# A graph layer with routing: norm statistics combined for sixteen graphs at once, running counts from a ninth rank block, weights from two exponentials

### Which function is being tuned?

```python
def _layernorm(x, axis=-1, eps=1e-05):
    m = jnp.mean(x, axis=axis, keepdims=True)
    v = jnp.var(x, axis=axis, keepdims=True)
    return (x - m) / jnp.sqrt(v + eps)

# x: (128, 128, 128) = graphs, nodes, features; adj: (128, 128)
# graph layer, x = x + gnn(_layernorm(x), adj, W, a):
    Wh = jnp.einsum('bnf,fo->bno', h, W)
    a1, a2 = (a[:Fout, 0], a[Fout:, 0])
    e = (Wh @ a1)[:, :, None] + (Wh @ a2)[:, None, :]
    e = jnp.where(e >= 0, e, 0.2 * e)
    e = jnp.where(adj_matrix[None] == 0, -jnp.inf, e)
    h_prime = jnp.einsum('bij,bjo->bio', jax.nn.softmax(e, axis=-1), Wh)
# expert layer, x = x + ffn(_layernorm(x), ...), 8 experts, H = 512:
    logits = xt @ Wr + br
    top_p, top_idx = jax.lax.top_k(jax.nn.softmax(logits, axis=-1), 2)
    weights = top_p / top_p.sum(axis=-1, keepdims=True)
    xn = (xt - mu) * jax.lax.rsqrt(var + LN_EPS)      # a second norm
    xe = xn[None, :, :] * ln_g[:, None, :] + ln_b[:, None, :]
    h = jax.nn.gelu(jnp.einsum('end,edh->enh', xe, W1) + b1[:, None, :], approximate=False)
    y = jnp.einsum('enh,ehd->end', h, W2) + b2[:, None, :]
    out = (weights[:, :, None] * <y of the token's two experts>).sum(axis=1)
```

### What was edited?

The mean and variance of a row are no longer joined by one aggregation instruction a graph: the two halves that the statistics instruction leaves (counts 1 and 4, sums 2 and 5) are combined for both norms and eight graphs each in wide operations, ahead of the inverse root. Scale and shift are kept in two alternating copies. Running counts: the one-hot tile gets a ninth, empty block, so that the ranks' last block is the group's count, which is added to a float row `base` on VectorE; `taken` and its matmul go, as does the count matmul at the end. The two weights are 1/(1+exp(g)) and 1/(1+exp(-g)) of a gap g whose sign says which expert comes first; the row numbers are written by GpSimd.

```diff
                 pe.wait_ge(both_ok, j + 1)
                 nc.tensor.matmul(rank_m, tri[:], hot[:], start=True, stop=False)
-                for s in range(1, OCT):
-                    nc.tensor.matmul(rank_m[:, s * 2 * E:], ones[:], hot[:, 0:OCT - s], start=False, stop=False)
-                nc.tensor.matmul(rank_m.rearrange("p (b l) -> p b l", l=2 * E), ones[:],
-                                 taken[:].rearrange("p l e -> p (l e)").unsqueeze(1).to_broadcast([P, OCT, 2 * E]),
-                                 start=False, stop=True).then_inc(rank_ps, 1)
+                for s in range(1, OCT + 1):
+                    last = nc.tensor.matmul(rank_m[:, s * 2 * E:], ones[:], hot[:, 0:OCT + 1 - s], start=False,
+                                            stop=(s == OCT))
+                last.then_inc(rank_ps, 1)
...
             def act_gap(act, j):
                 act.wait_ge(gap_ok, j + 1)
-                nc.scalar.activation(egap[:], gap[:], ACT.Exp).then_inc(egap_ok, 1)
-
-            def act_norm1(act, j):
-                act.wait_ge(root1_ok, 2 * j + 2)
+                for l, sign_of in enumerate((1.0, -1.0)):
...
-                                                scale=root2[:, b - HALF:b - HALF + 1])
+                                                bias=shift[r][:, 1, b:b + 1], scale=root[r][:, 2, b:b + 1])
                 last.then_inc(xh2_ok, 1)
 
+            def pool_ids(pool, j):
+                if j >= NS:
+                    pool.wait_ge(scattered[j % NS], 16 * OCT * (j // NS))
+                nc.gpsimd.iota(stage[j % NS][:, :, ID:ID + 1].bitcast(I32), pattern=[[N, OCT], [1, 1]], base=j * OCT * N,
+                               channel_multiplier=1).then_inc(id_ok, 1)
+
...
                     last.then_inc(h_read, 1)
 
-            def dve_moments2(dve, j):
+            def dve_moments2(dve, j, r):
                 chain = Chain(dve, moment2_step)
                 for h in range(2):
                     dve.wait_ge(h_read, 2 * j + h + 1)
                     for b in graphs(h):
-                        chain.mark(nc.vector.bn_stats(bn2[:, b, :], x1_of(j, b)))
-                for b in range(OCT):
-                    dve.wait_ge(moment2_step, b + 1)
-                    last = nc.vector.bn_aggr(mv2[:, b, :], bn2[:, b, :])
...
                 chain.mark(last)
 
             def dve_moments1(dve, j, r):
-                chain = Chain(dve, moment1_step)
                 dve.wait_ge(tok_in[j % TOKR], 16 * (j // TOKR + 1))
                 for b in range(OCT):
-                    chain.mark(nc.vector.bn_stats(bn[:, b, :], tok_of(j, b)))
+                    ins = nc.vector.bn_stats(bn[r][:, 0, b, :], tok_of(j, b))
+                    if b == OCT - 1:
+                        ins.then_inc(moment1_step, 1)
                     yield True
-                for b in range(OCT):
-                    dve.wait_ge(moment1_step, b + 1)
-                    last = nc.vector.bn_aggr(mv[r][:, b, :], bn[:, b, :])
-                    if b < OCT - 1:
-                        yield True
-                chain.mark(last)
+            def dve_roots(dve, one, two, r):
+
+
+                chain = Chain(dve, root_step)
+                n = slice(0 if one is not None else 1, 2 if two is not None else 1)
+                m = slice(n.start, 3 if two is not None else 1)
+                if one is not None:
+                    dve.wait_ge(moment1_step, one + 1)
+                if two is not None:
+                    dve.wait_ge(moment2_step, 1)
+                even, odd = bn[r][:, n, :, 1], bn[r][:, n, :, 4]
+                chain.mark(nc.vector.tensor_tensor(apart[:, n, :], even, odd, ALU.subtract))
+                yield True
+                nc.vector.tensor_tensor(mean[r][:, n, :], even, odd, ALU.add)
+                yield True
+                chain.mark(nc.vector.tensor_tensor(within2[:, n, :], bn[r][:, n, :, 2], bn[r][:, n, :, 5], ALU.add))
                 yield True
                 chain.follow()
-
-            def dve_roots(dve, one, r_one, two):
-
-
-                chain = Chain(dve, root_step)
-                if one is not None:
-                    chain.mark(nc.vector.tensor_scalar(var[:, 0, :], mv[r_one][:, :, 1], EPS, None, ALU.add))
+                chain.mark(nc.vector.scalar_tensor_tensor(apart[:, n, :], apart[:, n, :], 0.25, apart[:, n, :],
+                                                          ALU.mult, ALU.mult))
+                yield True
+                chain.follow()
+                chain.mark(nc.vector.scalar_tensor_tensor(vari[:, n, :], within2[:, n, :], 1.0 / D, apart[:, n, :],
+                                                          ALU.mult, ALU.add))
+                yield True
+                chain.follow()
+                if two is not None:
+
+
+                    nc.vector.tensor_scalar(var[:, 2, :], vari[:, 1, :], 1.0 + EPS, EPS * EPS, ALU.mult, ALU.add)
                     yield True
-                if two is not None:
-                    dve.wait_ge(moment2_step, OCT + 1)
-
-
-                    chain.mark(nc.vector.tensor_scalar(var[:, 1, :], mv2[:, :, 1], EPS, None, ALU.add))
+                chain.mark(nc.vector.tensor_scalar(var[:, n, :], vari[:, n, :], EPS, None, ALU.add))
+                yield True
+                chain.follow()
+
+                if one is not None and one >= 2:
+                    dve.wait_ge(xn_ok, 2 * one - 2)
+                if two is not None and two >= 2:
+                    dve.wait_ge(xh2_ok, two - 1)
+                chain.mark(nc.vector.tensor_scalar(seed[:, m, :].bitcast(I32), var[:, m, :].bitcast(I32),
+                                                   -0.5, ROOT_SEED, ALU.mult, ALU.add))
+                yield True
+                src, dst = seed, root[r]
+                for _ in range(3):
+                    chain.follow()
+                    chain.mark(nc.vector.tensor_tensor(tiny[:, m, :], src[:, m, :], src[:, m, :], ALU.mult))
                     yield True
                     chain.follow()
-                    chain.mark(nc.vector.scalar_tensor_tensor(var[:, 2, :], var[:, 1, :], EPS, mv2[:, :, 1],
-                                                              ALU.mult, ALU.add))
-                    yield True
-                n = slice(0 if one is not None else 1, 3 if two is not None else 1)
-                chain.follow()
-
-                chain.mark(nc.vector.tensor_scalar(seed[:, n, :].bitcast(I32), var[:, n, :].bitcast(I32),
-                                                   -0.5, ROOT_SEED, ALU.mult, ALU.add))
-                yield True
-
-                src, dst = seed, root
-                for _ in range(3):
-                    chain.follow()
-                    chain.mark(nc.vector.tensor_tensor(tiny[:, n, :], src[:, n, :], src[:, n, :], ALU.mult))
-                    yield True
-                    chain.follow()
-                    chain.mark(nc.vector.scalar_tensor_tensor(tiny[:, n, :], tiny[:, n, :], -0.5, var[:, n, :],
+                    chain.mark(nc.vector.scalar_tensor_tensor(tiny[:, m, :], tiny[:, m, :], -0.5, var[:, m, :],
                                                               ALU.mult, ALU.mult))
                     yield True
                     chain.follow()
-                    chain.mark(nc.vector.scalar_tensor_tensor(dst[:, n, :], tiny[:, n, :], 1.5, src[:, n, :],
+                    chain.mark(nc.vector.scalar_tensor_tensor(dst[:, m, :], tiny[:, m, :], 1.5, src[:, m, :],
                                                               ALU.add, ALU.mult))
                     yield True
                     src, dst = dst, src
                 chain.follow()
-                if two is not None:
-
-                    chain.mark(nc.vector.tensor_tensor(tiny[:, 0, :], var[:, 2, :], src[:, 2, :], ALU.mult))
-                    yield True
                 if one is not None:
-                    if one >= 1:
-                        dve.wait_ge(xn_ok, 2 * one)
-                    nc.vector.tensor_copy(root1[:], src[:, 0, :]).then_inc(root1_ok, 1)
-                    yield True
-                    nc.vector.scalar_tensor_tensor(shift1[:], mv[r_one][:, :, 0], -1.0, src[:, 0, :],
+                    if one >= 2:
+                        dve.wait_ge(xn_ok, 2 * one - 2)
+                    nc.vector.scalar_tensor_tensor(shift[r][:, 0, :], mean[r][:, 0, :], -0.5, root[r][:, 0, :],
                                                    ALU.mult, ALU.mult).then_inc(root1_ok, 1)
                     yield True
                 if two is not None:
-                    if two >= 1:
-                        dve.wait_ge(xh2_ok, two)
-                    nc.vector.tensor_copy(root2[:], src[:, 2, HALF:]).then_inc(root2_ok, 1)
+                    if two >= 2:
+                        dve.wait_ge(xh2_ok, two - 1)
+                    nc.vector.scalar_tensor_tensor(shift[r][:, 1, :], mean[r][:, 1, :], -0.5, root[r][:, 2, :],
```

(158 more changed lines are left out.)

1 line of the change is left out of this document (removed).

### What did one profiled run look like?

The page is one execution under the profiler, slowest core; times in us unless marked ns, Lnnn a source line. Parts: engine busy times, 40 slices in busy tenths (PEclk is TensorE's granted clock), DMA queues, the critical chain, the costliest instruction groups (busy, mean ns, idle before and its releaser), DMA issues.

```text
span 874.8 us, 19477 instructions
## 1 busy us (share of the span) xinstructions
PE 723.1 (83%) x4114; PEld 601.6 (69%) x4114; DVE 704.4 (81%) x2835; ACT 576.5 (66%) x1220; POOL 435.2 (50%) x447
## 2 busy tenths in 40 slices
PE   2887877787785460799999999999999999999990
PEld 1666766676675460588888888877888888888870
DVE  5689999999999890488888888877788878878870
ACT  2677767766775220577777777777777777777760
POOL 0004543453454613055655656666666657666663
PEclk9999999999997555799999999999999999999995
DMA  8612232421121286455674776788666556455320
GB/s 209 201 38 74 98 123 74 135 75 61 51 82 66 80 265 215 126 161 178 224 232 163 229 253 187 252 273 285 216 221 207 173 165 218 130 183 154 113 70 17
DMA packets 98785, 137.29 MB, mean 157 GB/s; under 512 B 11349, under 2 KB 79503, under 8 KB 98720
## 3 DMA queue, kind: packets, MB, share of 16 engines
q1 hardware_dynamic: 78944, 93.60, 34.6%
q0 software_dynamic: 18304, 42.39, 13.7%
q10 hardware_dynamic: 1472, 0.60, 0.3%
HBM read 53.19 MB, written 55.57 MB: 124 GB/s over the span
## 4 chain that ended last, share of the span: by engine, by line
PE 44%; issue 4%; SPq 4%; DMA 3%; POOL 3%; DVE 3%; ACT 1%; ACTq 0%; POOLq 0%; DVEq 0%
PE ps_l L1123 19%; PE ps_l L1135 18%; PE ps_x L1112 3%; PE ps_y L1144 3%; POOL out L1210 1%; SPq L1240 1%; DMA xs<-first_rows 1%; DVE hs L1192 1%; DMA second_rows<-xs 1%; SPq L1239 1%; POOL first_rows L111 1%; SPq L106 1%; DVE xs L1202 1%; DVE hs L1184 1%; DMA xs<-second_rows 1%
## 5 line engine op out<-in xcount | busy, mean ns | idle before, releaser
L1123 PE MATMUL ps_l<-xT,w1c 128*128 128x512 f32 x912 | 244.3, 403 | 2.1 <-DVE xT L1177 1.5
L111 POOL DMA_INDIRECT first_rows<-stage x128 | 126.3, 987 | 218.9 <-DVE stage L772 155.7
L1135 PE MATMUL ps_l<-hs,w2c 128*128 128x512 f32 x912 | 229.3, 400 | 0.0
L1192 DVE TENSOR_TENSOR hs<-hf,hs 128x512 fp32r<-128x512 f32 x304 | 211.0, 700 | 10.3 <-ACT hs L1164 2.2
L1216 POOL DMA_INDIRECT second_rows<-xs x152 | 152.7, 1005 | 121.2 <-DVE xs L1202 84.3
L1157 ACT ACTIVATE hf<-ps_l,bias 128x512 f32<-128x512 f32 x304 | 195.1, 689 | 21.8 <-DVE hs L1192 10.5
L1210 POOL DMA_INDIRECT out<-xs x152 | 154.2, 1015 | 87.8 <-DVE xs L1202 48.9
L1123 PEld LDWEIGHTS ps_l<-xT,w1c 128*128 128x128 f32 x912 | 166.9, 190 | 36.1 <-issue 2.9
L1135 PEld LDWEIGHTS ps_l<-hs,w2c 128*128 128x128 f32 x912 | 166.0, 189 | 32.6
L1184 DVE CAST hs<-hf 128x512 fp32r<-128x512 f32 x152 | 78.6, 517 | 76.7 <-ACT hf L1157 74.2
L1170 ACT ACTIVATE yT<-ps_l,bias 128x512 f32<-128x512 f32 x76 | 52.4, 690 | 99.9 <-PE ps_l L1135 99.9
(11 more groups left out here) (157 smaller groups left out, 999.2 us busy)
## 6 DMA issues: line engine op xcount, KB each, us to landing
xs<-first_rows SPq DMA_DIRECT2D x38, 520.0 KB, 4.0
xs<-second_rows SPq DMA_DIRECT2D x38, 516.0 KB, 3.9
w1c<-w1s SPq DMA_DIRECT2D x31, 512.0 KB
w2c<-w2s SPq DMA_DIRECT2D x31, 512.0 KB, 3.0
tok<-in_x SPq DMA_DIRECT2D x15, 512.0 KB, 5.0
first_rows<-zeros SPq DMA_DIRECT2D x8, 520.0 KB, 4.3
second_rows<-zeros SPq DMA_DIRECT2D x8, 516.0 KB, 5.7
second_rows<-xs POOLq DMA_INDIRECT x152
```

The source lines that it names most:

```text
L111: nc.gpsimd.indirect_dma_start(out=firsts_dram, out_offset=bass.IndirectOffsetOnAxis(ap=stage[r][:, b, SLOT1:SLOT1 + 1].bitcast(I32), axis=0),
L1123: last = nc.tensor.matmul(ps_l1[c][:], w1c[r][:, a, c * P:(c + 1) * P], xT[r][:, b, :], start=(n == 0), stop=(n == 2))
L1135: last = nc.tensor.matmul(ps_l2[:], w2c[r][:, a, c * D:(c + 1) * D], hs[r][:, b, c, :], start=(c == 0 and n == 0), stop=(c == HC - 1 and n ...
L1192: nc.vector.tensor_tensor(hs[q % 2][:, 1, c, :], hf[c][:], hs[q % 2][:, 0, c, :].bitcast(F32), ALU.subtract).then_inc(low_ok, 1)
```

### What were the times without the change?

| what | value |
|---|---|
| time, median of 3 runs | 881.99 us (879.57 to 884.93) |
| profiled execution: its time, its span | 876.57 us, 874.8 us |
| busy over the span | PE 83%, DVE 81%, ACT 66%, POOL 50% |
| 180 to 200 us, busy of 20 us | PE 13.94, DVE 19.62, ACT 13.56, POOL 8.79; granted clock 1.00 |
| scores' reciprocal (one a round), 15 times | first 34.7 us, last 269.5 us |
| VectorE, first half-norm to next reciprocal | 184.29 to 187.88 us |
| eight steps of three streams with statistics | 195.35 to 198.61 us, 0.41 each |
| steps with aggregations in their place | 198.61, 198.90, 199.19, 199.48 us: 0.29 each |
| eight aggregations of the second norm | 194.81 to 195.35 us |
| ScalarE's exponential of the gap, 8 values a row | 0.21 us, the next begins 0.11 us after it |
| last logits step, tails table, first tile of experts | 302.97, 309.80, 353.94 us |

### What was expected?

VectorE looked like the graph stage's bound, but in a ring of 16.7 us that hides its saving; 1 to 2 us over 13 rounds plus about 1 us at the end gave 879 us, range 864 to 885.

### Faster or slower?

The edit hardly moved the run time (+0.28%).

The changed kernel takes 882.71 us (median of 20 runs, 879.95 to 885.86) against 880.20 us for the kernel before (20 runs): ratio 1.0028, 95% interval 1.0015 to 1.0042. So 17.7 us less VectorE work in the profiled execution bought nothing, and about 2.5 us were lost. The profiled execution took 882.37 us (before: 876.57 us; that one was among the faster of its kernel, so the two traces lie 5.8 us apart, more than the medians).

The account below looks back on a forecast made before the run.

Parts of the forecast that it names:

- the 1.5 forecast: Graph stage: some 1.5 us less VectorE work per round, which over 13 rounds would be 20 us.
- the ring and its length: Graph stage, VectorE to ScalarE and TensorE and back: 5.5 + 11.1 + 0.1 = 16.7 us, nearly the old 16.8.
- VectorE's saving turns into a wait: Graph stage: with the ring at 16.7 us a round, VectorE's saved work becomes a wait for the logits.
- the late gap costs: VectorE's expert choice: gap handed over three operations later, so logits to gap take about 5.5 us instead of 4.8.
- over 13 rounds 1 to 2 us are gained: Graph stage: all that remains of VectorE's saving once the ring sets the rounds, 1 to 2 us in total.
- 1 us at the end: After the graph rounds: about 1 us gained, as the counts need no TensorE pass before the tails are filled.
- what the statistics part saves: Sixteen small aggregations leave each round: 0.54 us for the second norm's eight, about 0.7 us of slots for the others.
- the prediction expected 2.2: VectorE from the first half-norm to the next reciprocal: about 2.2 us instead of 3.59.

### Why was the prediction wrong?

**The main cause.** In the kernel before, VectorE set the rounds of the graph stage; in the changed one a ring does: VectorE's choice, then ScalarE's norms, then TensorE's transposes and logits, then the choice again. VectorE's own work did fall by 1.6 us a round, about the 1.5 forecast (16.83 us before; now a round of 16.69 us with a wait of 1.45 in it), but the saving became its wait for the logits, 18.9 us from 100 to 300 us where it had been 1.1. What shows it are two kernels with 1.3 us of useless VectorE work added to each round. The kernel before went from 878.8 to 895.4 us, ratio 1.0191. The changed kernel went only from 1.0028 to 1.0063 of the kernel before, with quiet rounds as long as without that work and the wait for the logits down from 1.4 to 0.26 us.

**Right: the ring and its length.** The prediction summed 5.5 us from logits to the handing over of the gap and a ring of 16.7 us, and said that VectorE's saving turns into a wait. Measured were 5.48 us to the gap, 5.89 us to the first norm, and a quiet round of 16.69 us against 16.82. That the late gap costs was right too: with the gap handed on before its sign, which leaves ScalarE waiting for the norm's shift alone, the first norm started after 5.39 us, quiet rounds were 16.21 us, and the kernel took 878.0 us, 0.9991 of the kernel before.

**Wrong: "over 13 rounds 1 to 2 us are gained".** With this gain and 1 us at the end the prediction forecast 879 us, below the kernel before; measured were 882.7 us, 0.28% above it. The step priced quiet rounds only. In some rounds TensorE's granted clock falls to 0.5 (1.2 GHz) for 3.4 us, and where that happens at the transposes of the second norm, 10.4 to 11.2 us after the logits were taken, the logits begin 5.00 to 5.26 us after the transposes do, instead of 3.59. The kernel before had 0.95 us of slack in the ring (the time by which the logits were there before VectorE asked for them), so that such a round cost 0.8 us (17.59 against 16.82). The change used the slack up: such a round costs 1.5 us (18.17 against 16.69). With the statistics part alone the ring was 5.40 + 10.80 = 16.2 us in rounds of 16.66, a slack of 0.46, and a drop cost 1.1 us; with no slack and the gap handed on early it cost 1.63. So the price of a drop at this place is about 1.6 us less the slack. A drop at another place is nearly free: in the changed kernel with added VectorE work, three drops that came 6.3 to 6.7 us after the logits made their rounds less than 0.1 us longer, with no slack in the ring.

Either trace has two of the dear drops in the 11 rounds in the middle: nine quiet rounds gained 0.13 us each, the two others lost 0.59 us each, and the eleven took 186.63 us before and 186.59 after. The trace of before already held such rounds (17.6 us, with the clock at 0.57 from 155 to 159 us), and the prediction didn't read it.

The levels are the two that the changed kernel's rows show, 0.5 and 1.00 granted. The Trainium skill, page "TensorE: Matmul & The Clock Gate", Part 1, gives these two levels, 1.2 and 2.4 GHz, and says that the number of matmuls that run slow until the clock first rises varies from run to run. The trace agrees on the levels. Ahead of the fall at 192.4 us in the changed kernel TensorE had been busy for 2.41 of the 4 us from 188 us on, and its longest idle stretches in this round were 1.76 and 1.44 us; the quiet round before had the same ones and no fall.

**Mis-sized: what the statistics part saves.** The prediction gave the aggregations 0.54 us a round at one place and 0.7 us of slots at the other. With the statistics part alone the round got only 0.15 us shorter. The row of eight is gone with its 0.54 us, but from the logits to VectorE's first half-norm it is 5.83 us instead of 5.52, because the wide combination brings more dependent steps ahead of the roots, and just ahead of the logits 0.08 us came on. The other eight aggregations stood between dependent steps: with one of them a step took 0.29 us, without it 0.26. The shift for ScalarE's first norm is later too, so that this norm begins 5.40 us after the logits instead of 5.10. The kernel took 882.8 us with this part alone, 1.0043 of the kernel before. What VectorE saved it saved at the weights and counts: from the first half-norm to the next reciprocal it needs 1.99 us now, where it needed 3.59 (the prediction expected 2.2).

**Right, and small: the end.** The tails table now comes 6.11 us after the last logits instead of 6.83. It gave 0.7 us of the 1 us forecast.

**What stays open.** Why the median is 2.5 us higher, and not level, isn't shown. The rounds in the middle came out even. The profiled execution of the changed kernel lost 3.0 us before its first choice, and it had 10.2 us at half clock between the clock's first rise and that choice, where that of before had 3.4. Over the traces with the order of TensorE's work unchanged the first logits were taken at 59.1 us without such a piece, 60.2 with 3.4 us of it, 63.2 and 63.6 with 10.2 us (61.3 and 62.2 with 3.4 us and added VectorE work). The 59.1 us belong to a kernel that is the changed one up to there, so in that execution the changed code wasn't slower before the first choice. Whether the changed kernel draws more such pieces in every run isn't shown. The mean granted clock over the span, 0.931 in 20 runs against 0.933 in 23, doesn't tell: the kernel that hands the gap on early had 0.929 in 12 runs and was as fast as the kernel before. So what is shown is why the saving brought nothing; that the 2.5 us come from dearer or more frequent drops is likely and not shown.

### What carries over to other kernels?

When one engine is nearly always busy, look at the wait for what comes back to it, and write down the ring's length beside the engine's own work: their difference (here 0.95 us of 16.8) is all that a saving outside the ring can bring, and it is also what hides a clock drop in the ring. Work that is taken from the busy engine but put between the ring's input and its output is a loss; the thing to shorten is the way to the instruction that releases the next engine. A small instruction between dependent ones can cost far less than it lasts (here 0.03 us a step for 0.17 us of aggregation), so its busy time isn't its price; and a useless dose of work in both kernels is a cheap test of which engine sets the pace.

### What did the runs show of the hardware?

With TensorE's work in its given order the clock drops in the rounds of the graph stage came in pieces of 3.4 us at half clock, some of 6.8, and were far from rare: from 60 to 245 us the changed kernel had 2, the kernel before 2, the one that hands the gap on early 5, the one with the statistics part alone 4, the changed kernel with added VectorE work 6, and the kernel before with that work 9 in eleven rounds, though its rounds were the longest of these (18.0 us). So their number doesn't go by the length of a round. What one costs goes by where it falls: 1.5 us in a round without slack at the second norm's transposes, under 0.1 us some 4 us earlier. With the logits moved ahead of the next front, the same TensorE work in another order, the clock was 0.76 over that stretch instead of 0.98 (0.75 in the kernel before) and rounds grew by 3 us, in both kernels alike. The rounds there also had a new wait of VectorE for the exponential, 31.5 and 23.9 us from 100 to 300 us, and the share of each isn't separated.

A batch-norm aggregation of 128x6 elements is 0.17 us long in the profile, but eight in a row take 0.54 us, and one in a gap of dependent streams pushed the next instruction back by 0.09 us and yet lengthened the step by only 0.03 (0.29 us with it, 0.26 in the kernel without).
